# A graph layer on one core: one tile of eight gathered by one-hot products instead of by an indirect DMA, in every second group

**Profile.** The page is one execution under the profiler, slowest core; times in us unless marked ns, Lnnn a source line. Parts: engine busy times, 40 slices in busy tenths (PEclk is TensorE's granted clock), DMA queues, the critical chain, the costliest instruction groups (busy, mean ns, idle before and its releaser), DMA issues. The chain is left out here.

```text
span 8356.3 us, 188597 instructions
## 1 busy us (share of the span) xinstructions
PE 7305.3 (87%) x52097; PEld 6363.7 (76%) x52097; DVE 6442.7 (77%) x16833; ACT 4454.5 (53%) x8278; POOL 5813.1 (70%) x4953
## 2 busy tenths in 40 slices
PE   6888888888888888888888886999999999999998
PEld 5666666666666666666666664999999999999996
DVE  6666666666666666666666667999999999999997
ACT  3333333333333333333333334878778777777874
POOL 5666666666666666666666664888888888888886
PEclk8999999999999999999999998999999999999999
DMA  2000000000000000000000003444444455554443
GB/s 50 16 16 16 16 16 16 16 16 16 16 16 16 16 16 16 16 16 16 16 16 16 16 16 97 74 72 75 73 74 73 73 72 74 73 74 73 75 72 65
DMA packets 702593, 335.08 MB, mean 40 GB/s; under 512 B 423055, under 2 KB 646234, under 8 KB 702562
## 3 DMA queue, kind: packets, MB, share of 16 engines
q1 hardware_dynamic: 365248, 264.73, 12.6%
q0 software_dynamic: 336128, 66.50, 11.7%
q10 hardware_dynamic: 1186, 3.51, 0.1%
HBM read 301.49 MB, written 32.76 MB: 40 GB/s over the span
## 5 line engine op out<-in xcount | busy, mean ns | idle before, releaser
L728 POOL DMA_INDIRECT xg<-gather_rows,idx x3232 | 3144.1, 973 | 1898.8 <-issue 1867.8
L838 PE MATMUL ps_w<-W2s,hT 128*128 128x256 f32 x12928 | 3360.3, 417 | 155.0 <-issue 144.7
L838 PEld LDWEIGHTS ps_w<-W2s,hT 128*128 128x128 f32 x12928 | 2731.9, 212 | 777.2 <-issue 265.2
L1590 POOL DMA_INDIRECT sums<-total,row x1616 | 2573.5, 1593 | 527.9 <-issue 437.9
L1553 PE MATMUL ps_wide<-hot_col,placed 128*128 128x392 f32 x12928 | 2435.1, 345 | 6.9 <-DVE placed L1389 3.5
L1553 PEld LDWEIGHTS ps_wide<-hot_col,placed 128*128 128x128 f32 x12928 | 2314.0, 196 | 30.4 <-issue 11.1
L767 ACT ACTIVATE hT<-ps_h,b1c 128x512 f32<-128x512 f32 x1616 | 1022.4, 682 | 2434.2 <-PE ps_h L826 1951.8
L899 DVE TENSOR_TENSOR prod<-ps_w,xg 128x512 f32<-128x512 f32 x1616 | 1094.3, 690 | 1291.9 <-remote 1028.9
L1389 DVE SCALAR_TENSOR_TENSOR placed<-ps_r,src_r,halves 128x512 fp32r<-128x512 f32 x1616 | 1096.6, 739 | 0.1
L1488 ACT ACTIVATE square<-iota_col,minus_col 128x784 bf16<-128x784 int16 x1212 | 1059.3, 937 | 67.0 <-issue 52.6
L906 DVE TENSOR_REDUCE msg<-prod 128x32 f32<-128x512 f32 x1616 | 1058.8, 676 | 0.0
(11 more groups left out here) (203 smaller groups left out, 4679.8 us busy)
## 6 DMA issues: line engine op xcount, KB each, us to landing
dst_row<-dst_rows SPq DMA_DIRECT2D x404, 256.0 KB
xg<-gather_rows,idx POOLq DMA_INDIRECT x3232
src_row<-src_rows SPq DMA_DIRECT2D x404, 128.0 KB
q_win<-q_rows SPq DMA_DIRECT2D x404, 96.0 KB
ea<-in_edge_attr SPq DMA_DIRECT2D x404, 64.0 KB
sums<-total,row POOLq DMA_INDIRECT x1616
e<-in_edge_attr SPq DMA_DIRECT2D x404, 32.0 KB
q_rows<-Q SPq DMA_DIRECT2D x12, 768.0 KB, 5.4
```

The lines of the kernel that those rows point to most:

```text
L728: pool.indirect_dma_start(xg[r][:, t, :], None, k.rows, bass.IndirectOffsetOnAxis(ap=idx[r][:, t:t + 1], axis=0)).then_inc(xg_in[r][t], 16)
L838: last = pe.matmul(bank[:, w, :, :].rearrange("p i o -> p (i o)"), hT[half][:, j, col:col + P], k.W2[:, j, :], start=(j == 0), stop=(j == 1))
L1590: pool.indirect_dma_start(k.sums[t], bass.IndirectOffsetOnAxis(ap=row[r][:, t:t + 1], axis=0), total[r][:, t, :], None, compute_op=ALU.add ...
```

**Old kernel.**

| | us |
|---|---|
| median of three runs (lowest, highest) | 8322.5 (8317.77, 8359.64) |
| the profiled execution: its own time | 8358.09 |
| its span, first to last instruction | 8356.3 |
| busy in the span: PE | 7305.3 (87%) |
| DVE | 6442.7 (77%) |
| POOL | 5813.1 (70%) |
| ACT | 4454.5 (53%) |
| PEld (weight loads, beside PE) | 6363.7 (76%) |
| mean granted clock of TensorE | 0.940 |

**Computes.**

```python
h = jnp.maximum(_layernorm(x, axis=-1), 0.0)
...
h = jax.nn.relu(edge_attr @ W1 + b1)                      # 16 -> 256 for each edge
w_edge = (h @ W2 + b2).reshape(-1, ind, out_dim)          # a 16 x 16 matrix for each edge
msgs = jnp.einsum('ei,eio->eo', x[src], w_edge)           # the source node's row, times it
aggr = jax.ops.segment_sum(msgs, dst, num_segments=n_nodes)
out = aggr + x @ root + bias
```

**Patch.** In the groups with r = 1 and r = 3 of each lap but the first (`DENSE`), the eighth tile is not gathered by DMA. The node table is seen as 500 columns of 25 rows (node = 25 x column + row; the 500 columns are four chunks of 125 partitions) and held in SBUF, in two fp32r parts (high and low). Setup stores the column of each edge of the eighth tile (`col_rows`). For such a group SP loads one row of 128 columns to 125 partitions; DVE compares it with the lane numbers (`one_hot_columns`, four comparisons, two groups ahead); PE multiplies the one-hots with the table (`gather_dense`, one group ahead, four chunks by two parts, 400 output columns in the rest of the bank `ps_a`), between `turn` and `scatter`; DVE then keeps one of 25 rows (`pick_rows`: a product with a one-hot over the rows, and a sum) and writes it where the gather would have. The half of `xg` with the row times b2 stays zero for such tiles; instead PE adds b2 to the tile's matrices by one more product of one row (`with_b2`). SP's and PE's loops unroll four groups now.

```diff
+DENSE = (1, 3)
+WHOLE = float(3 << 22)
...
+        self.KN, self.KP, self.KR = 4, 125, 25
+        assert self.KN * self.KP * self.KR == n
...
+            sp.wait_ge(col_step, 3 * CH)
+            for i, (g0, n) in enumerate(chunks):
+                sp.dma_start(k.col_rows[g0:g0 + n, :], col[0:n, i, :]).then_inc(rows_out, 16)
...
+            steps = 0
+            for i, (g0, n) in enumerate(chunks):
+                pool.tensor_scalar(col[0:n, i, :], flt[1][i][:, T - 1::T], 1.0 / S.KR, 0.5 / S.KR - 0.5,
+                                   ALU.mult, ALU.add).then_inc(col_step, 1)
+            for move in (WHOLE, -WHOLE):
+                steps += CH
+                pool.wait_ge(col_step, steps)
+                for i, (g0, n) in enumerate(chunks):
+                    pool.tensor_scalar(col[0:n, i, :], col[0:n, i, :], move, None, ALU.add).then_inc(col_step, 1)
...
+            a.activation(k.b2_oi[0:1, :, :], nodes.b2_io[0:1, :, :].rearrange("a i o -> a o i"), ACT.Copy)
...
+    KN, KP, KR = S.KN, S.KP, S.KR
+    rows_in = sb("rows_in", [KP, KN, KR * 2 * D], f32)
+    node_hi, node_lo = (sb(f"node_{n}", [KP, KN * KR, D], f32r) for n in ("hi", "lo"))
+    col_b = [sb(f"col_b{i}", [KP, P], f32) for i in range(2)]
+    hot_c = [sb(f"hot_c{i}", [KP, KN, P], f32r) for i in range(2)]
+    lane = sb("lane", [P, KN], f32)
+    picked = sb("picked", [P, KR, D], f32)
+    node_col, node_row = sb("node_col", [P, G], f32), sb("node_row", [P, G], f32)
...
-    ps_a = ps("ps_a", [P, W, 3, D])
+    ps_all = ps("ps_a", [P, 512])
+    ps_a = ps_all[:, 0:W * 3 * D].rearrange("p (w a o) -> p w a o", w=W, a=3)
+    ps_n = ps_all[:, W * 3 * D:W * 3 * D + KR * D]
...
+    def dense(r, lap):
+        return r in DENSE and not (isinstance(lap, int) and lap == 0)
+    def later(g, r, lap, by):
+        r, lap = (r + by) % RING, lap + (r + by) // RING
+        return dense(r, lap) and not (isinstance(g, int) and g + by >= G), r, lap
+    def count(r, lap):
+        return (lap - 1) * ND + (DENSE.index(r) + 1)
...
+                def load(g, r, lap):
+                    s = r % 2
                     e0 = min(g * GE, S.E - GE) if isinstance(g, int) else sp.snap(g * GE)
                     need(sp, q["ea_used"], g - 1)
                     sp.dma_start(ea[s][:, :, :].rearrange("p t f -> p (t f)"),
                                  ea16[bass.ds(e0, GE), :].rearrange("(p t) f -> p (t f)", t=T)
                                  ).then_inc(ea_in[s], 16)
-                each(sp, G, load, tail=2)
+                    if dense(r, lap):
+                        i = DENSE.index(r) % 2
+                        need(sp, q["col_free"], count(r, lap) - 2)
+                        sp.dma_start(col_b[i][:, :], k.col_rows[bass.ds(g, 1), :].broadcast_to([KP, P])
+                                     ).then_inc(q[f"col_in{i}"], 16)
+                    if isinstance(g, int) and g == 1:
+                        sp.dma_start(rows_in[:, :, :],
+                                     k.rows[0:S.N, :].rearrange("(k p r) f -> p k (r f)", p=KP, r=KR)
+                                     ).then_inc(q["node_in"], 16)
+                each_ring(sp, G, load, RING, 2)
...
-                    for t in range(T):
+                    for t in range(T - 1 if dense(r, use) else T):
...
+                    if isinstance(g, int) and g == 2:
+                        a.wait_ge(q["node_in"], 16)
+                        a.activation(node_hi[:, :, :],
+                                     rows_in[:, :, :].rearrange("p k (r f) -> p (k r) f", f=2 * D)[:, :, 0:D],
+                                     ACT.Copy).then_inc(q["node_hi_ready"], 1)
...
+                            with_b2 = biased and 4 * half + 2 * u + w == T - 1
                             for j in range(2):
-                                last = pe.matmul(bank[:, w, :, :].rearrange("p i o -> p (i o)"),
-                                                 hT[half][:, j, col:col + P], k.W2[:, j, :],
-                                                 start=(j == 0), stop=(j == 1))
+                                last = pe.matmul(to, hT[half][:, j, col:col + P], k.W2[:, j, :],
+                                                 start=(j == 0), stop=(j == 1 and not with_b2))
+                            if with_b2:
+                                last = pe.matmul(to, k.ones[0:1, :],
+                                                 k.b2_oi[0:1, :, :].rearrange("a o i -> a (o i)"),
+                                                 start=False, stop=True)
...
+                def gather_dense(g, r, n):
+                    pe.wait_ge(q["hot_c_ready"], n)
+                    pe.wait_ge(q["node_ready"], 1)
+                    need(pe, q["ps_a_free"], g - 1)
+                    for c in range(KN):
+                        for a, table in enumerate((node_hi, node_lo)):
+                            pe.matmul(ps_n, hot_c[DENSE.index(r) % 2][:, c, :],
+                                      table[:, c * KR:(c + 1) * KR, :].rearrange("p r f -> p (r f)"),
+                                      start=(c == 0 and a == 0), stop=(c == KN - 1 and a == 1),
+                                      skip_group_check=True)
...
-                    edge_weights(g * 2 + 1, 1, (0, 1))
+                    edge_weights(g * 2 + 1, 1, (0, 1), dense(r, lap))
...
+                    todo, r1, lap1 = later(g, r, lap, 1)
+                    if todo:
+                        gather_dense(g, r1, count(r1, lap1))
                     if ahead or g >= 1:
                         scatter(g - 1, 1 - s)
-                each(pe, G, body, head=4, tail=2)
+                each_ring(pe, G, body, RING, 2)
...
-                        v.wait_ge(xg_in[r][t], 16 * (lap + 1))
+                        if t == T - 1 and dense(r, lap):
+                            v.wait_ge(q["dense_x"], count(r, lap))
+                        else:
+                            v.wait_ge(xg_in[r][t], 16 * (lap + 1))
...
+                def one_hot_columns(r, lap):
+                    n, i = count(r, lap), DENSE.index(r) % 2
+                    v.wait_ge(q[f"col_in{i}"], 16 * ((lap - 1) * (ND // 2) + (DENSE.index(r) // 2 + 1)))
+                    for c in range(KN):
+                        last = v.tensor_scalar(hot_c[i][:, c, :], col_b[i][:, :], lane[0:KP, c:c + 1], None,
+                                               ALU.is_equal)
+                    last.then_inc(q["hot_c_ready"], 1)
+                    v.wait_ge(q["hot_c_ready"], n)
+                    v.sem_inc(q["col_free"], 1)
+                def pick_rows(g, r, n):
+                    v.wait_ge(q["scattered"], g)
+                    v.scalar_tensor_tensor(
+                        picked[:, :, :], k.iota[:, 0:KR].unsqueeze(2).broadcast_to([P, KR, D]),
+                        node_row[:, bass.ds(g + 1, 1)], ps_n.rearrange("p (r f) -> p r f", f=D),
+                        ALU.is_equal, ALU.mult).then_inc(q["picked_ready"], 1)
+                    v.wait_ge(q["picked_ready"], n)
+                    v.tensor_reduce(xg[r][:, T - 1, 0:D], picked[:, :, :].rearrange("p r f -> p f r"), X, ALU.add
+                                    ).then_inc(q["dense_x"], 1)
+                def node_tables():
+                    v.wait_ge(q["node_hi_ready"], 1)
+                    v.tensor_tensor(node_lo[:, :, :],
+                                    rows_in[:, :, :].rearrange("p k (r f) -> p (k r) f", f=2 * D)[:, :, 0:D],
+                                    node_hi[:, :, :].bitcast(f32), ALU.subtract).then_inc(q["node_ready"], 1)
...
+                    todo, r2, lap2 = later(g, r, lap, 2)
+                    if todo:
+                        one_hot_columns(r2, lap2)
+                    todo, r1, lap1 = later(g, r, lap, 1)
+                    if todo:
+                        pick_rows(g, r1, count(r1, lap1))
```

More of the change, by code:

```diff
@@ L161, in build @@
                   for t in range(TABLES)]
+        k.col_rows = nc.dram_tensor("col_rows", (S.G, P), f32, kind="Internal").ap()
         k.q_rows = nc.dram_tensor("q_rows", (P * S.QB, 3 * P), bf16, kind="Internal").ap()
@@ L494, in __init__ @@
         self.w1, self.r1, self.r2 = (sb(f"w1_{n}", [D, 256], f32) for n in ("raw", "r1", "r2"))
+        self.W2_io = sb("W2io", [P, 2, 256], f32)
+        self.b2_io = sb("b2_io", [1, D, D], f32)
         self.part = [sb(f"w1part{i}", [D, 256], bf16) for i in range(3)]
@@ L703, in layer0 @@
     c_.close()
+    ND = len(DENSE)
+    assert ND % 2 == 0 and G % RING == 0
+    def dense(r, lap):
[5 more added lines that the diff above has]
+        return (lap - 1) * ND + (DENSE.index(r) + 1)
     with nc.Fori(0, n_passes) as _:
@@ L709, in _ @@
             def _(sp):
-                def load(g, s, use):
+                def load(g, r, lap):
+                    s = r % 2
                     e0 = min(g * GE, S.E - GE) if isinstance(g, int) else sp.snap(g * GE)
@@ L828, in hidden, with edge_weights @@
```

(25 more changed lines are left out.)

17 lines of the change are left out of this document (11 added, 6 removed).

**Forecast.** The prediction took the loop of gather batches and the pauses their ends set off as the bound: -250 (gathers) + 40 (comparisons) + 6 (first gathers) = -204 us, from 8322.5 to 8118 us; range 8040 to 8350.

**After the run.** The kernel now needs 2.5% less time.

The changed kernel takes 8137.5 us (median of 8 runs, 8129.65 to 8140.97) against 8349.3 us for the kernel before in the same comparison (8 runs, 8317.77 to 8360.78): ratio 0.9753, 95% interval 0.9737 to 0.9769. That is 212 us less; the forecast was 204 us less (8118 from 8322.5, which is a ratio of 0.9754). The profiled execution ran 8135.8 us, against 8358.1 before: 222.3 less.

A forecast was written before the change was run, and what follows sets the result against it.

The forecast's parts named there:

- The loop: First layer, each group: gather batch, 1.4 us, PE's transposes signal, 0.9 us, next batch; the gathers' end ends PE's pause.
- The removed gathers: Groups r = 1 and 3 after the first lap: 200 gathers less at 1.25 us each, 250 us saved.
- The comparisons: Four new DVE comparisons a dense group lengthen a gather beside them by 0.2 us: 40 us, range 30 to 152.
- rival (1): Comparisons shut POOL out for their whole length, or DVE's work counts: 152 instead of 40 us, 8230 us; chance 0.14.
- PE's added work hidden, at a cost of nothing,: Dense products and b2 row, 2.0 us a dense group, fit PE's idle time with 1.2 us spare in two groups.
- rival (3): PE sets the time with a fixed pause, so its added 2.0 us a dense group show: 8729 us, slower; chance 0.14.
- DVE's added work: Comparisons and picking, 1.9 to 2.2 us a dense group, hidden; 240 us if DVE became the bound.
- Setup: 12 small POOL instructions and four more stores before the layer: 3.6 us, hidden; 8 us would show at 1.57 each.
- The sum: Whole kernel: -250 + 40 + 6 = -204 us, giving 8118 us from the median of 8322.5.
- Rival (2): No gain: PE's pause is its own, the missing gather only lengthens POOL's wait; about 8340 us, up to 8369; chance 0.10.

The follow-up runs named there:

- the two kernels of the first pair: Kernel before with one gather less in dense groups, nothing in its place: ratio 0.9681; kernel after with that gather put back into an unused buffer: ratio 1.0077.
- four ways of doing away with it: Before with transposes moved earlier: ratio 1.2262; after without POOL's wait for transposes: 1.0850; after with batches cut by a wait: 1.0116; with 0.75 us idle mid-batch: 8381.2 us.

**Why the prediction was right, and where it was not.**

**The loop.** That the time of a group is its batch plus a pause that the batch's end sets off is shown by the ninth gather (+1.24 us a group in one trace) and by the removed one; the groups came nearly as forecast, 11.1 and 12.7 us on the mean (forecast 11.2 to 11.4 and 12.4). The pause stayed within the forecast's 2.3 to 2.6 us behind seven gathers (2.52) and not behind eight (2.84). One of the rows behind the forecast was read too strongly: at the start of the layer PE did not stand from 88 to 96.32 us but went on by one or two products at a time, at 89.25, 90.67, 92.07, 92.79 and 94.89 us in its timeline. So PE is slowed there, not stopped.

**The removed gathers.** 250 us forecast, 268 measured by the kernel that only removes. Ten batches of before had a late gather, about 1 us each, and the kernel that only removes has none, which may be 10 of the 18 us, if the kernel before has them on that chip as well; the rest is open.

**The comparisons** were mis-sized: 40 us forecast, 7.7 measured for what was taken off them, and some 16 by the one gather shown, so 0.04 to 0.08 us a group and not 0.2. The rows that I took it from the earlier trace rows showed 0.30 us beside four comparisons of another width; these lengthen a gather by 0.08 us where the timeline of after shows them. With it falls rival (1). The Trainium skill, page "SBUF — State Buffer", section "Who interferes with whom", has a DVE instruction that takes both ports shut GpSimd out for its whole length; by that, if these comparisons take both ports, which no row shows, the gather of 2009.60 would have stood still until they ended at 2010.20, 0.60 us. It took 0.08 us more than others, so the trace does not agree with a stop of the whole length here.

**PE's added work hidden, at a cost of nothing,** is the step that failed. On the mean the cover was there, and larger than forecast: two groups took 21.7 us of PE (2 x 10.83) instead of 22.4, with the granted clock at 0.93 instead of 0.91 and the edge products at a mean of 404 ns instead of 417 in the steady stretch, and PE's idle time fell to 1.07 us a group, not to 0.6. But the forecast counted this cover over two groups, while all of the added work falls between the transposes of one group and the next, in the group of eight gathers, where it lengthens the pause by 0.25 us. The dense products stand behind one group's transposes, and so ahead of the next group's. Measured, seven of the eight products cost 27 us and the b2 row 10. So rival (3), which said that PE's work would lie on the path, holds for some 40 of its 400 us.

**DVE's added work.** 1.9 to 2.2 us a group forecast; 0.87 + 0.62 + 0.82 = 2.3 measured, the reduce over 400 elements 0.82 instead of 0.58. No run takes the picking out; of the 41 to 58 us that the added work costs, the other parts make 45 to 53 (27, 10, and 8 to 16 for the comparisons), so if the parts add up, little is left for it. Setup was hidden: the first gather starts at 60.85 us, 60.68 before.

**The sum** came out within 8 us by luck, as the misses cancel: 268 less 58 is 210, 250 less 46 was 204. Rival (2), no gain, is out by the two kernels of the first pair.

**What to carry to other kernels.**

To find whether an engine's work or its waiting sets the time, add one unit of that work in a copy and look at the pause: the ninth gather answered in one run what the idle shares could not. Work that is hidden on the mean can still show where it falls all into one group: here 2.0 us of PE in every second group, with PE idle 1.07 us a group, cost about 0.25 us of pause in each of those. A pause that looks like waste may be the time in which the other engines get their signals: four ways of doing away with it cost some 290 to 1877 us.

**What the runs showed of the hardware.**

PE's signals to other engines come late while POOL makes indirect gathers one after the other: 0.42 us from the start of PE's products to ACT in a pause, 5.2 and 4.7 us (2003.04 to 2008.28, 2016.50 to 2021.16) beside gathers, where they came 0.14 and 1.68 us after the last gather's end. Others come through in time beside gathers (2005.88 to 2006.30). What in the chip holds them no row shows, and whether it is POOL's making of the gathers or their transfers was not tested: by the profile page of after a gather lands 2.4 us after its issue (median), so 1.4 to 1.5 us after POOL has done with it, near the moments at which the pauses let PE's signals through. The groups with the transposes moved, where the signal can come before the last gather's end, speak against the last landing as the general cause. The Trainium skill, page "SBUF — State Buffer", section "Who interferes with whom", also has the sentence "PE and ACT never wait on anyone", which is about SBUF's ports. On signals, this case shows PE's consumers waiting beside POOL's gathers.
